# Where the routing's counts are summed over the partitions: GpSimd's all-reduce or a product with ones

## The diff under test

The all-reduce on GpSimd goes. In each pair that has a sum, TensorE multiplies the counts (128 partitions by 7 or 1 columns) with a 128 by 128 matrix of ones. The result goes to the bank `xb`, in the order qA, qB, kA, total, kB, and VectorE copies it to `tot` between its turn for kA and its third `red`. TensorE issues the product after the projection kA and ahead of the last `times_v` and `mxs(3)`.

```diff
+                order += [(w, p + 2) for w in ("qA", "qB", "kA")] if ahead else []
+                order += [("total", p)] if kind in TOTALS and TOTALS[kind] + p < SUMS else []
+                order += [("kB", p + 2)] if ahead else []
...
+        TOTALS = {"even": 0, "odd": PAIRS}
...
+            def total(xs, e, p):
+
+                k = TOTALS[xs[1]] + p
+                width = CANDS if 1 <= k <= ROUNDS else 1
+                pe.wait_ge(x_read, x_at(xs, ("total", p)))
+                pe.wait_ge(rt_count, SUMS * e + k + 1)
+                T.matmul(xb[:, 0:width], t["ones"][:], cnt[:, 0:width], start=True, stop=True).then_inc(x_full, 1)
...
                     mxs(2)
                     proj("kA")
+                    if ("total", p) in X[xs[1]]:
+                        total(xs, i, p)
                     if p:
                         times_v(*prev, 3)
                     mxs(3)
...
+            def take_total(xs, p):
+
+                n = x_at(xs, ("total", p))
+                dve.wait_ge(x_full, n + 1)
+                V_.tensor_copy(tot[:], xb[:, 0:CANDS]).then_inc(x_read, 1)
+
+            def total_taken(xs, k):
+
+                dve.wait_ge(x_read, x_at(xs, ("total", k % PAIRS)) + 1)
...
                     red(2)
                     turn("kA")
+                    if ("total", p) in X[xs[1]]:
+                        take_total(xs, p)
                     red(3)
...
-            def sum_partitions(e, j):
-
-                width = CANDS if 1 <= j <= ROUNDS else 1
-                pool.wait_ge(rt_count, SUMS * e + j + 1)
-                pool.sem_inc(rt_asked, 1)
-                G.partition_all_reduce(tot[:, 0:width], cnt[:, 0:width], P, RADD).then_inc(rt_total, 1)
...
-                    if not last_two and PAIRS * odd + p < SUMS:
-                        sum_partitions(i, PAIRS * odd + p)
```

More of the change, by code:

```diff
@@ L13 @@
 AX = mybir.AxisListType
-RADD = bass.bass_isa.ReduceOp.add
 P = 128
@@ L333, in attention_stage @@
         z_loaded, res_loaded, res_stored, reload = sem("z_loaded"), sem("res_loaded"), sem("res_stored"), sem("reload")
-        rt_step, rt_asked, rt_count, rt_total, rt_list, rt_rows, rt_scattered = [
-            sem("rt_" + n) for n in ("step", "asked", "count", "total", "list", "rows", "scattered")]
+        rt_step, rt_count, rt_list, rt_rows, rt_scattered = [
+            sem("rt_" + n) for n in ("step", "count", "list", "rows", "scattered")]
         start = sem("start")
@@ L361, in x_order @@
                 order += [("den", p - 1)] if p else []
-                order += [(w, p + 2) for w in ("qA", "qB", "kA", "kB")] if p + 2 < PAIRS or kind != "odd_last" else []
+                ahead = p + 2 < PAIRS or kind != "odd_last"
+                order += [(w, p + 2) for w in ("qA", "qB", "kA")] if ahead else []
+                order += [("total", p)] if kind in TOTALS and TOTALS[kind] + p < SUMS else []
+                order += [("kB", p + 2)] if ahead else []
                 order += [("list", j) for j in range(2) if LIST_AT.get((kind, j)) == p]
             return order + [("den", PAIRS - 1)]
+        ROUNDS = len(SHIFTS)
+        SUMS = ROUNDS + 2
+        TOTALS = {"even": 0, "odd": PAIRS}
         LIST_AT = {("odd", 0): 4, ("odd", 1): 5, ("even_last", 1): 0}
@@ L379, in x_at @@
             return xs[0] + X[xs[1]][use]
-        ROUNDS = len(SHIFTS)
-        SUMS = ROUNDS + 2
         assert SUMS - 1 == PAIRS + LIST_AT["odd", 0]
@@ L733, in route_sign, with route_begin @@
                 dve.sem_inc(rt_count, 1)
-            def route_begin(e):
+            def route_begin(e, xs):
                 s = t["scores"][:, bass.ds(e, 1), :].rearrange("p o t -> p (o t)")
-                dve.wait_ge(rt_total, SUMS * e + 1)
+                total_taken(xs, 0)
                 link(V_.tensor_scalar(neg, tot[:, 0:1], float(C), None, ALU.is_lt))
@@ L755, in route_ask, with route_take @@
                 dve.sem_inc(rt_count, 1)
-            def route_take(e, r):
-                dve.wait_ge(rt_total, SUMS * e + r + 2)
+            def route_take(e, xs, r):
+                total_taken(xs, r + 1)
                 width = 1 if r == ROUNDS - 1 else CANDS
@@ L789, in route_choose @@
             def route_choose(e, xs):
-                dve.wait_ge(rt_total, SUMS * e + SUMS)
+                total_taken(xs, SUMS - 1)
                 link(V_.tensor_scalar(one[:, 6:7], tot[:, 0:1], -1.0, float(C), ALU.mult, ALU.add))
@@ L835, in route_second @@
                 elif k == 0:
-                    route_begin(e)
+                    route_begin(e, xs)
                 elif k <= ROUNDS:
-                    route_take(e, k - 1)
+                    route_take(e, xs, k - 1)
                 elif k == ROUNDS + 1:
```

## The program it belongs to

```python
def balanced_assignment(scores):
    T, E = scores.shape
    C = T // E
    taken = jnp.zeros((T,), dtype=bool)
    parts = []
    for e in range(E):
        s = jnp.where(taken, -jnp.inf, scores[:, e])
        _, idx = jax.lax.top_k(s, C)
        parts.append(idx)
        taken = taken.at[idx].set(True)
    return jnp.concatenate(parts)

xn = _layernorm(x, axis=-1)
x = x + attn(xn) + ffn(xn)   # ffn: each expert works on its C = 1024 tokens
```

## Where the time went without the edit

| | before |
|---|---|
| time, median of 3 runs | 3529.23 us (3523.86 to 3530.86) |
| profiled execution | 3519.53 us, its span 3517.5 us |
| TensorE matmul busy | 3150.4 us, 90% of the span |
| VectorE busy | 2330.2 us, 66% |
| ScalarE busy | 1471.8 us, 42% |
| GpSimd busy | 977.2 us, 28% |
| granted TensorE clock, mean | 0.968 |
| first and last all-reduce start | 211.7 us and 2608.7 us |

### Its profile

One profiled execution on the slowest core, in us unless ns is written; L12 is line 12 of the kernel. 1 busy time (PEld: TensorE's weight loads), 2 busy tenths in 40 slices (PEclk: granted clock), 3 DMA queues, 4 the chain that ended last, 5 costly groups with the idle time before them and its releaser, 6 DMA issues. The chain is left out here.

```text
span 3517.5 us, 42077 instructions
## 1 busy us (share of the span) xinstructions
PE 3150.4 (90%) x13308; PEld 1782.4 (51%) x13308; DVE 2330.2 (66%) x3435; ACT 1471.8 (42%) x1959; POOL 977.2 (28%) x780
## 2 busy tenths in 40 slices
PE   4589998999999989999999899999999999698888
PEld 1244544454545444545454545454545454387777
DVE  4468585858575858585858576858585747366655
ACT  3444453535344535453535353535344444132222
POOL 2222221212131212221312131312221434354543
PEclk8689999999999999999999999999999999899999
DMA  6300000000000000000000000000000000323231
GB/s 221 131 1 7 13 7 13 7 13 7 13 7 13 7 13 7 13 7 13 7 13 7 13 7 13 7 13 7 13 7 12 7 13 1 93 81 104 79 105 37
DMA packets 77835, 100.94 MB, mean 29 GB/s; under 512 B 16688, under 2 KB 60592, under 8 KB 77360
## 3 DMA queue, kind: packets, MB, share of 16 engines
q1 hardware_dynamic: 67248, 72.97, 6.3%
q0 software_dynamic: 10368, 25.21, 2.2%
HBM read 64.57 MB, written 33.59 MB: 28 GB/s over the span
## 5 line engine op out<-in xcount | busy, mean ns | idle before, releaser
L675 ACT ACTIVATE at_probs<-at_ring 128x1024 f32<-128x1024 f32 x512 | 523.8, 1023 | 725.8 <-PE at_ring L509 722.7
L859 DVE TENSOR_REDUCE at_mx<-at_maxima 128x2 f32<-128x1024 f32 x512 | 621.0, 1213 | 47.0 <-PE at_maxima L491 34.2
L519 PE MATMUL at_out<-at_probs,at_V 128*64 128x512 f32 x2048 | 520.6, 610 | 11.3 <-DVE at_oT L894 11.3
L491 PE MATMUL at_maxima<-at_kA,at_qC 128*128 128x512 f32 x1024 | 379.6, 452 | 103.9 <-DVE at_kA L850 61.2
L529 PE MATMUL at_mixed<-at_probs,ones 128*64 128x512 f32 x2048 | 466.9, 598 | 0.0
L850 DVE TENSOR_TENSOR at_kA<-at_kr,at_kA 64x512 fp32r<-64x512 f32 x256 | 206.5, 806 | 335.4 <-ACT at_kA L662 325.2
L508 PE MATMUL at_ring<-at_qC,at_kA 128*128 128x512 f32 x1024 | 421.9, 412 | 1.4 <-ACT at_V L685 0.3
L986 POOL TENSOR_TENSOR at_qr<-at_rot 128x512 f32<-128x512 f32 x128 | 162.6, 1271 | 922.0 <-issue 604.4
L509 PE MATMUL at_ring<-at_qD,at_kB 72*128 72x512 f32 x1024 | 407.9, 398 | 0.0
L491 PEld LDWEIGHTS at_maxima<-at_kA,at_qC 128*128 128x128 f32 x1024 | 157.2, 191 | 453.6 <-DVE at_mx L859 226.5
L979 POOL TENSOR_TENSOR at_qD<-at_qr,at_qC 64x512 fp32r<-64x512 f32 x128 | 210.3, 1643 | 511.8 <-ACT at_kA L662 511.6
(11 more groups left out here) (162 smaller groups left out, 4829.1 us busy)
## 6 DMA issues: line engine op xcount, KB each, us to landing
rows_scratch<-ln_zb SPq DMA_DIRECT2D x16, 1024.0 KB, 8.5
at_zr<-rows_scratch SPq DMA_DIRECT2D x32, 512.0 KB, 3.4
ff_raw<-in_w SPq DMA_DIRECT2D x16, 1024.0 KB, 8.2
ln_x<-in_x SPq DMA_DIRECT2D x16, 512.0 KB, 3.9
rows_scratch<-at_zr SPq DMA_DIRECT2D x16, 512.0 KB, 3.0
raw_wq<-in_wq SPq DMA_DIRECT2D x1, 1024.0 KB
raw_wk<-in_wk SPq DMA_DIRECT2D x1, 1024.0 KB
at_wo<-in_woT SPq DMA_DIRECT2D x1, 1024.0 KB
```

The costliest lines, as they stand in the source:

```text
L491: last = T.matmul(mb[:, i], qC[:, par, head, q * P:(q + 1) * P], kA[:, par, head], start=True, stop=True)
L519: last = T.matmul(po[head * DH:(head + 1) * DH], V[:, kt, h * DH:(h + 1) * DH], probs[:, p % 2, kt, head], start=(kt == 0), stop=(kt == TQ ...
L675: A.activation(probs[:, p % 2, kt], ring[ring_local(b, "S", p, kt) % 2][:], ACT.Exp, scale=SCALE).then_inc(ring_read, 1)
L859: V_.tensor_reduce(mx[:, 2 * j:2 * j + 2], mb[:], AX.X, ALU.max, negate=True).then_inc(m_read, 1)
```

## Forecast, written ahead of the run

The prediction took a pair to be bound by a loop between TensorE and VectorE. Delays of 154 and 15 us, 169 in all, less a gain of 50, were given as about +117 us, or 3645 us; range 3590 to 3700 us.

## Timing with the edit

The kernel now needs 6.5% more time.

| | before | after |
|---|---|---|
| time, median | 3528.20 us (4 runs, 3523.86 to 3530.86) | 3754.03 us (4 runs, 3751.12 to 3764.22) |
| profiled execution's span | 3517.5 us | 3750.5 us |
| TensorE busy | 3150.4 us, 90% | 3284.6 us, 88% |
| VectorE busy | 2330.2 us, 66% | 2353.5 us, 63% |
| GpSimd busy | 977.2 us, 28% | 902.6 us, 24% |

The ratio is 1.0647, with a 95% interval of 1.0623 to 1.067: about 226 us slower, where 117 were forecast. The measured time lies above the whole range of the prediction.

A forecast was written before the change was run, and what follows sets the result against it.

The forecast's parts named there:

- the delay: TensorE's product waits for VectorE's read of kA; maxima 2.0 us later in 77 pairs, about 1.1 us in 14: 169 us.
- the gain: All-reduce gone from GpSimd: of TensorE's 61.2 us wait for the rest of kA before its first maxima, 50 us counted back.
- 169: Time lost to late maxima: 154 us in 77 pairs with a V product, 15 us in 14 first pairs.
- the loop: TensorE and VectorE bound each pair by waiting on each other; VectorE's steps from third reduction to row maxima have no slack.
- the 5.94 us ahead of the all-reduce's record: GpSimd idle time, counted with 0.49 us record and 7.06 us behind it as the all-reduce's: about 13.5 us per pair.
- The way to the other side: VectorE, not held up at a pair's start, runs ahead and absorbs the wait: 61 us gained, about 3470 us; faster 0.09.

## Review

### Why the prediction was wrong

The main cause of the outcome is the wait that the product brings to TensorE. Its PSUM bank is shared with the projections, so it may start only when VectorE has read kA, and TensorE takes its matmuls in order: it stood idle 147.0 us in sum before the 91 products, with a ready V product and ready maxima behind them. With the product issued behind these two the same work took 3536.2 us against 3521.1 for the kernel before; with the wait alone added to the kernel before, no product and no all-reduce moved, it took 3664.1 us. Of the 226 us, 131 are left when the wait is filled with other matmuls; the rest, about 98 us, is the low clock behind the wait.

The Trainium skill, in TensorE: Matmul & The Clock Gate, Part 2, states that matmuls stay in program order and only weight loads are pulled ahead. The trace agrees: a V product that was ready did not pass the waiting product.

- The place and the size of the delay were right. The prediction had the maxima start 2.0 us later in a pair; they start 2.07 us later (2.14 us after VectorE's turn for kA begins, against 0.07). It summed the delay less the gain to 117 us (its terms, 169 less 50, give 119). With the wait filled with other matmuls and the delay kept, the kernel took 3651.8 us, 131 us above the kernel before. A pair grew by 1.8 us at full clock (18.4 to 20.2), so the loop had a little slack where the prediction counted none.
- The step that failed: a wait was priced as lost time only, with every matmul behind it at full speed. Behind the wait the granted clock was 0.50, the 1.2 GHz level, in many pairs, and these pairs took 21.6 us where those at full clock took 20.2. The mean of the whole execution fell from 0.968 to 0.938. In time at the lower level, twice the missing share, that is 2 x 0.062 x 3750.5 = 465 us against 2 x 0.032 x 3517.5 = 225 us. Filling the wait brought the clock back to 0.966 and about 100 us with it, so that term was missing in the sum, and it is nearly as large as all that was in it. The trace of the kernel before gave little sign of it. It has waits of TensorE of like length, such as 1.46 us ahead of the maxima at 1117.45, but a few in a sequence and not one in every pair, and its clock stood at 0.99 from 200 to 2600 us; the change put a wait of 1.62 us in the mean into every pair with a sum.
- The Trainium skill, in TensorE: Matmul & The Clock Gate, Part 1, says that the clock is gated between two levels by how busy the engine has recently been, and in its section on HAM oscillation describes a matmul kernel in which a wait for data in every tile brings the clock down in every tile. The trace agrees on the levels (0.50 and 1.00) and on the kind of pattern; here the clock comes down in part of the pairs.
- The gain was taken too high, and added where it does not add. TensorE's wait for the rest of kA fell from 61.2 to 21.3 us, by 40 us, where 50 were counted. But most of it falls without the gain: with the wait alone added to the kernel before and the all-reduce in its place, it fell to 32.2 us as well. And where no delay was in the way, the loop got none of it back in a typical pair: before, a pair with a sum took 18.4 us, and with the product in the place without a wait it took 18.8 (GpSimd's steps at 1127.83 and 1146.63 us), because VectorE's turn for kB then waits for the copy of the sum.
- The prediction read the 5.94 us ahead of the all-reduce's record as part of it, though that row names VectorE behind them. The reading holds: in the next pair the counts were written by 1132.09 and GpSimd's step before ended at 1137.05, and the record came only at 1142.80.
- The way to the other side, that VectorE's lead absorbs the wait, did not happen: VectorE's third reduction waited 1.65 us for the late maxima, so VectorE had no lead left at that place to give.

That the clock falls because of the idle time is shown by the filled wait. What decides in which pairs it falls is not shown: two neighbouring pairs with the same wait of 1.69 us differed, and behind the wait of 1.46 us in the kernel before it stayed at 1.00 (third number from the end of the second row):

```profile
1117.45 0.73 PE L491 MATMUL at_maxima<-at_kA,at_qC 128*128 128x512 f32 x2 [1.46 <-DVE at_kA L850]
```

```profile
1117.45:1121.00 3.55, 3.38 (x12) 1.29 (x12) 3.36 (x5) 3.45 (x6) 1.09 (x1) 1.00 0.02 5
```

### What to carry to other kernels

A small product put on the busiest engine costs what it waits for, not what it takes: look at who must have read its bank and operands, and what stands behind it in program order. Issue it behind work that is ready, even if its own result comes later; here one V product moved ahead of it was worth 175 us, and V product and maxima together 211 us. And where TensorE runs at full clock with short gaps, price a new gap that comes back in every pair twice, once as delay and once as matmuls at half speed behind it: here 131 and 98 us.

### What the runs showed of the hardware

- Gaps and the clock, one gap in each pair with a sum: 0.29 us of idle before the product left the mean clock at 0.966, 0.68 us at 0.965, 1.61 us followed at once by the V product (the all-reduce still in place) gave 0.957, and 1.69 us followed by the two narrow passes with 7 columns gave 0.938. The kernel before has 0.968. Whether the narrow passes or something else makes the step from 0.957 to 0.938 is not shown.
- GpSimd's all-reduce of 128 x 7 values has a record of 0.49 us, but the engine's next step comes 13.5 us after its last one. Once it is gone, the next step comes 10.5 us after the last one and names VectorE as what it waited for, which supports reading the idle time around the record as its own.
- VectorE's comparison of 128x448 values has two durations. It took 0.62 or 0.63 us wherever no elementwise step of GpSimd ran beside it, and 1.74 us where it began together with GpSimd's subtraction for the rest of q. Of the 77 comparisons, 6 are the long kind (1.66 us and more) in the kernel before, and 49 with the product behind the maxima. Here is one of each, first from the kernel before, then from that one:

```profile
1149.33 0.63 DVE L752 TENSOR_TENSOR at_rt_ge<-at_rt_v,at_rt_cand 128x448 f32<-128x448 f32 x1
```

```profile
1116.06 1.29 POOL L1004 TENSOR_TENSOR at_qD<-at_qr,at_qC 64x512 fp32r<-64x512 f32 x1 [0.73 <-ACT at_kA L675]
...
1116.10 1.74 DVE L775 TENSOR_TENSOR at_rt_ge<-at_rt_v,at_rt_cand 128x448 f32<-128x448 f32 x1
```
